# Causal attention layers: the four weighed sums of a turn stand in slots 9, 13, 2 and 5 instead of 13, 13, 5 and 5

## The diff under test

Only the causal table changes; the same numbers stand in the full layer's table already. The four numbers are the slots of groups 0, 1, 2 and 3. Groups 0 and 1 stand in the turn in which their first heads are taken, groups 2 and 3 in the one after.

```diff
 SLOTS = {
     "max": (0, 1, 2, 3, 4, 6, 7, 8, 9, 10, 11, 12),
-    "weigh": (13, 13, 5, 5),
+    "weigh": (9, 13, 2, 5),
     "turn_max": None, "turn_max_now": 14, "turn_x": 4, "project_v": 5, "project_qk": 6, "turn_out": 7, "stack_k": 10, "turn_norm": 12, "stack_q": 12,
     "project_out": 15,
```

## The computation

```python
energy = einsum('nqhd,nkhd->nqkh', q, k)                   # full, head size 4
out = einsum('nqkh,nkhd->nqhd', softmax(energy / sqrt(8)), v)
...
scores = einsum('bqhd,bkhd->bhqk', q, k) / sqrt(8)         # causal, head size 8, twice
scores = where(causal, scores, lowest)
out = einsum('bhqk,bkhd->bqhd', softmax(scores), v)
...
x = layernorm(x + ffn(x))                                  # experts, after each block's attention
```

## The kernel as it stood

| | |
|---|---|
| time, median of 3 runs | 1548.14 us (1547.28 to 1550.44) |
| the profiled execution: time | 1544.62 us |
| the profiled execution: span | 1542.9 us |
| TensorE (PE) busy | 1331.5 us, 86% |
| VectorE (DVE) busy | 1092.6 us, 71% |
| ScalarE (ACT) busy | 873.9 us, 57% |
| GpSimd (POOL) busy | 609.9 us, 40% |
| weighed sums, first causal layer | 1024 products, from 340.3 to 631.8 us |
| weighed sums, second causal layer | 1024 products, from 922.5 to 1205.7 us |

### Profiler output for the unedited kernel

How to read it: one execution, slowest core, us unless ns; L and a number is a source line. 1 busy time by engine, 2 the same in 40 slices (tenths; PEclk the granted TensorE clock), 3 DMA queues, 4 the chain that set the end, 5 groups by cost and what they waited for, 6 DMA issues and landing times. The chain is left out here.

```text
span 1542.9 us, 31014 instructions
## 1 busy us (share of the span) xinstructions
PE 1331.5 (86%) x9379; PEld 980.2 (64%) x9441; DVE 1092.6 (71%) x2509; ACT 873.9 (57%) x1702; POOL 609.9 (40%) x1169
## 2 busy tenths in 40 slices
PE   4899999989999999449999279999999379999997
PEld 2677777667777777336776157777777256666664
DVE  2788878756787777449999167777775177777775
ACT  1577777766776666337777046666666333333331
POOL 5011111235677777734433637777764200000000
PEclk9999999999999999769999589999999689999999
DMA  6343332122222221134443322222210300001000
GB/s 208 92 132 96 99 103 71 42 49 49 56 63 62 61 57 48 38 101 129 151 140 110 102 65 59 64 63 63 62 43 22 124 24 1 21 28 34 16 14 14
DMA packets 113935, 107.12 MB, mean 69 GB/s; under 512 B 21328, under 2 KB 93712, under 8 KB 113552
## 3 DMA queue, kind: packets, MB, share of 16 engines
q1 hardware_dynamic: 105600, 89.89, 21.1%
q0 software_dynamic: 4672, 11.54, 2.4%
q10 hardware_dynamic: 3536, 4.15, 0.8%
HBM read 47.20 MB, written 37.36 MB: 55 GB/s over the span
## 5 line engine op out<-in xcount | busy, mean ns | idle before, releaser
L988 DVE TENSOR_REDUCE ab_neg_max<-ab_ps_max 128x2 f32<-128x512 f32 (+1 forms) x448 | 298.0, 686 | 102.4 <-PE ab_ps_max L679 63.4
L858 ACT ACTIVATE ab_probs<-ab_ps_exp 128x512 f32<-128x512 f32 (+1 forms) x512 | 270.9, 543 | 133.0 <-PE ab_ps_exp L661 67.9
L679 PE MATMUL ab_ps_max<-k_blocks,ab_q_stack 128*128 128x512 f32 x448 | 216.5, 486 | 26.7 <-DMA k_blocks<-ab_k_stack 15.5
L661 PE MATMUL ab_ps_exp<-ab_q_shift,k_blocks 128*128 128x256 f32 x768 | 202.5, 321 | 0.4 <-ACT ab_probs L858 0.4
L1563 ACT ACTIVATE e_hidden<-e_ps_h 128x512 f32<-128x512 f32 (+1 forms) x104 | 62.1, 597 | 180.6 <-PE e_ps_h L1449 158.1
L988 DVE TENSOR_REDUCE c_neg_max<-c_ps_max 128x2 f32<-128x512 f32 (+1 forms) x192 | 128.7, 685 | 49.9 <-remote 23.6
L661 PEld LDWEIGHTS ab_ps_exp<-ab_q_shift,k_blocks 128*128 128x128 f32 x768 | 144.9, 192 | 12.3 <-ACT ab_probs L858 1.4
L858 ACT ACTIVATE c_probs<-c_ps_exp 128x384 f32<-128x384 f32 x256 | 121.7, 490 | 54.0 <-PE c_ps_exp L659 50.7
L679 PEld LDWEIGHTS ab_ps_max<-k_blocks,ab_q_stack 128*128 128x128 f32 x448 | 86.4, 194 | 69.5 <-DVE ab_neg_max L988 45.8
L1426 POOL TENSOR_TENSOR e_rstd<-e_var_eps,e_neg_half 128x4 f32<-128x4 f32 x8 | 8.1, 1010 | 307.2 <-DVE e_var_eps L1642 307.2
L1477 PE MATMUL e_ps_y<-e_scaled,e_w_out 128*128 128x512 f32 (+1 forms) x208 | 107.4, 599 | 10.4 <-DVE e_scaled L1774 10.4
(11 more groups left out here) (339 smaller groups left out, 3515.8 us busy)
## 6 DMA issues: line engine op xcount, KB each, us to landing
routing_slots_x<-ab_zeros SPq DMA_DIRECT2D x64, 284.0 KB, 3.2
e_w_raw<-in_r_weights SPq DMA_DIRECT2D x23, 514.5 KB, 4.2
k_blocks<-ab_k_stack SPq DMA_DIRECT2D x64, 128.0 KB, 2.6
k_blocks<-c_k_stack SPq DMA_DIRECT2D x64, 128.0 KB, 2.5
e_x_in<-routing_slots_x SPq DMA_DIRECT2D x23, 256.0 KB, 2.6
routing_slots_y<-e_y_rows SPq DMA_DIRECT2D x23, 256.0 KB, 2.0
k_blocks<-ab_k_stack SPq DMA_DIRECT2D x128, 32.0 KB, 2.0
after_stage<-ab_y_out SPq DMA_DIRECT2D x32, 128.0 KB, 2.1
```

The lines of the kernel that those rows point to most:

```text
L661: ins = pe.matmul(bank[:, kt * S:kt * S + S], keys, m.q_shift[:, b.r, G, :], start=(kt == 0), stop=True, skip_group_check=True)
L679: ins = pe.matmul(bank, queries, blocks, start=True, stop=not causal, skip_group_check=True)
L858: act.activation(m.probs[:, h, 0:b.layer.EW], ps_exp[:, h % 2, 0:b.layer.EW], ACT.Exp, scale=SCALE).then_inc(exp_done, 1)
L988: dve.tensor_reduce(m.neg_max[:, qt, GH * G + heads.start:GH * G + heads.stop], ps_max[:, n % 2, :].rearrange("p (h k) -> p h k", h=nh), A ...
```

## Expected

TensorE was taken to bound the causal layers' turns. Entry 0.46 plus lost cover 0.64 less relief 0.42 gave about +0.7 us a turn; 30 turns give 21 us, so 1569 us, between 1556 and 1579 in 8 of 10 cases.

## On the chip

New time over old: 1.0179, so slower.

| | before | after |
|---|---|---|
| time, median | 1548.14 us (1546.59 to 1550.44, 5 runs) | 1575.13 us (1574.56 to 1580.61, 5 runs) |
| ratio, 95% interval | | 1.0179 (1.0160 to 1.0197) |
| profiled execution: time, span | 1544.62 us, 1542.9 us | 1578.21 us, 1576.5 us |
| PE busy | 1331.5 us | 1345.3 us |
| one turn, first causal layer, mean of 8 | 19.44 us | 20.20 us |

The account below looks back on a forecast made before the run.

Parts of the forecast that it names:

- Lost cover in slot 13: Before the turning of the maxima, one group comes 0.64 us earlier than two; TensorE's idle time grows from 0.33 to 0.97 us.
- Relief of 0.42 us: At slot 10, the 0.40 us wait for VectorE's reduction disappears behind the group now in slot 9; taken as 0.42 us.
- Entry cost of 0.23 us: Per split pair: two groups alone cost 1.76 us against 1.53 us together; two splits add 0.46 us a turn.
- slot 2 now delays both; I add nothing: In slot 5, POOL's masks end near the last group's start, but slot 2 delays both; nothing added.
- The strongest way to the other side: Slots 2 and 9 let VectorE and ScalarE run ahead, hiding entry cost; only 0.4 us relief left, 1536 us; faster 0.08.

Follow-up runs that it names:

- the second comparison: The changed kernel as it is, run again beside the short-mask kernel, against another set of runs of the kernel before: 1578.25 us, ratio 1.0207.

## Looking back

### Why it came out 27 us slower, and where the forecast was right and wrong

The main cause: in the causal layers TensorE runs its program in order and is nearly always at work, and half of each pair of groups was moved away from a place where it cost little. A turn is one sequence's share of the program, cut into slots 0 to 15; a group is the weighed sums of four heads, 16 products. In slot 13 the pair stood in front of the turning of the maxima, which waits for ScalarE's copy of the queries, and in slot 5 its first group stood in front of the second, which waits for GpSimd's last mask. Moving half of the pair out of slot 13 gained nothing, and out of slot 5 less than the half had taken; in slot 2, where nothing waits, the moved group costs its full time, 0.88 us a turn, and in slot 9 its time less a gap of 0.56 us that it fills.

This can be summed from steps between starts, from the last scores in front of the place (`L659`) to the first instruction behind it, in us, as means over eight turns:

| | first layer before | after | second layer before | after |
|---|---|---|---|---|
| slot 9 | 0.63 | 1.01 | 0.62 | 1.01 |
| slot 13 | 1.99 | 1.99 | 1.99 | 1.99 |
| slot 2 | 0.06 | 0.94 | 0.06 | 0.94 |
| slot 5 | 1.61 | 1.08 | 1.67 | 1.48 |
| sum | 4.29 | 5.02 | 4.34 | 5.42 |

That is +0.73 and +1.08 us a turn, against turns that are 0.76 and 0.87 us longer. In the second layer 0.21 us a turn is won back elsewhere; 0.07 us of it is in slot 10 and 0.06 us in slot 3, where the step behind the scores fell from 0.13 and 0.12 to 0.06 us.

Not all of the loss lies in the turns. From the first to the last addition to the queries, fifteen turns a layer, the changed kernel took 25.4 us longer in its first profile, where one turn met a granted clock of 0.57, and 21.9 us in its second. Behind the last addition, where the pipeline empties, another 6.2 and 6.7 us were lost. From there to the first addition of the second layer it took 294.4 us before and 297.4 and 297.9 us after, and from the second layer's last addition to the end 353.3 us before and 356.6 and 356.5 us after. Two things are seen there. Groups wait longer for their masks, the last one of the second layer 1.44 us where it was 0.66 us. And the granted clock falls a little sooner: in the 27 us behind the first layer's last addition its mean is 0.92 before and 0.84 and 0.85 after, and in the 25 us behind the second's 0.88 before and 0.85 after.

- *The direction and the size (about +0.7 us a turn, 30 turns, 21 us, 1569 us).* Right in direction and within the range; too small by 6 us, and in the second comparison, where the kernel was 30.5 us slower, by 9.5 us. That 30 turns made 21.9 us in the second profile is partly luck: waits for masks that were left out, a relief put too small and time won back elsewhere nearly cancel. What was missing in the total is mostly the 6 to 7 us where the pipeline empties, for which the forecast had no term.
- *Lost cover in slot 13: the wait for ScalarE's copy of the queries grows from 0.33 to 0.97 us.* Right: 0.98 us, and 7.9 us in eight turns instead of 2.7. ScalarE needs 3.4 us from the start of the copy of the keys to the start of that of the queries, in every one of the turns measured, before, after and with either half or the whole pair moved. With the whole pair behind the turning of the maxima the wait rose by 1.44 us a turn and the kernel took 50 us more. This is shown.
- *Relief of 0.42 us: the wait at slot 10 for VectorE's reduction goes when a group stands in front of it in slot 9.* The wait did go. With group 0 alone in slot 9 the waits for the reductions in the first layer vanished. But the gap was worth more than the idle time written beside it, 0.40 us: between starts it was 0.62 us where a usual step is 0.06 us, so 0.56 us. So group 0's move cost only 0.33 and 0.30 us a turn, 11 us in all, where the forecast's entry, cover and relief give 0.45 us a turn.
- *Entry cost of 0.23 us for each pair that is split.* Right in kind: a pair split by one head's scores, its groups in the same slot and the waits for other engines as before, took 0.35 and 0.38 us more a turn, 9 us in all. Part of it came from standing behind transposes there, and 0.05 and 0.14 us were waits for DMA; a lone group between scores takes 0.88 us net in slot 2, as forecast (0.94 less the usual 0.06), where half a pair had been 0.77. The Trainium skill, page "TensorEngine Tiling (Array Packing)", section "Key Properties", says that changing the tiling mode drains TensorE. The sums use 32 columns of the array and their neighbours 128, so the cost of 0.23 us a split is in line with it, but no run here shows the drain itself.
- *GpSimd's masks: "slot 2 now delays both; I add nothing".* This is the step that failed. The chain to be covered runs from the scores of head 15 in slot 3 over its exponential to the mask, and group 3 uses it in slot 5. Slot 2 stands in front of the whole chain and shortens nothing of it; the first group of the pair in slot 5 had covered its last part, and it was taken away. In the second layer the mask ends at 1029.79 us and the group starts at 1029.84 us, 0.41 us late; in the first layer the mask ends at 517.25 us and the group starts at 517.30 us, 0.15 us late. With a short last mask the changed kernel fell from 1578.25 to 1566.55 us, and the turn by 0.15 and 0.39 us. That is the same loss of cover as in slot 13, in a second place. Group 0 met its own mask in slot 9 as well: in five of the eight turns of the first layer it came some 0.25 us behind the scores instead of 0.15 us, and one of these has 0.18 us of waiting for the mask at its weight loads. The kernel before had a sign of it: the weight loads of group 3 in the second layer waited 0.21 us for the mask behind the pair's first group.
- *The strongest way to the other side (ScalarE runs ahead and copies the queries earlier, 1536 us).* It did not happen: the chain on ScalarE starts from TensorE's own stacked keys in slot 10, so it comes later as TensorE does.

The busy time in the profile misleads here. For the same products PE is busy 13.8 us more over the span, part of it at a lower clock, and 3.9 us more in the sixteen turns compared, while weight loading stands at 980.2 and 980.5 us over the span. The Trainium skill, page "Perfetto Trace Analysis", section "Identifying the Most-Contended Engine", says that matmul busy time is a poor measure of how close TensorE is to its limit and names the share of time spent loading weights as one of two better ones. The trace agrees in so far as the weight loads show that the work did not grow; its ends and gaps did.

Some things stay open. In the second layer 0.08 us a turn of the 0.21 us won back elsewhere was not traced. The short mask gained 10.8 us by the profiled spans; 9.8 us of it are placed, in the turns and behind the second layer's last addition. Where the pipeline empties, the share of the masks and that of the clock were not separated: with group 2 alone moved to slot 2 this part was 5.1 us, with group 0 alone moved to slot 9 it was 1.2 us, and with the whole pair of slot 13 behind the turning, it was 4.2 us.

### What to carry to other kernels

Before work is moved along the program of the engine that bounds a stage, look at the first instruction behind its old place: if that one starts when another engine's chain ends, moving the work away gains nothing there, and the new place pays in full. Look for every chain that ends within the time of the piece moved, not only for the waits that the profile lists for the matmuls: a wait behind the piece may have no row there until the piece is gone, and here only the weight loads of the kernel before showed it. Count the filling and emptying of a pipeline apart from its steady turns. Short products in another shape are best kept together.

### What the runs showed of the hardware that was not expected

- The idle time written beside a row understates a gap of TensorE. The wait for VectorE's reductions was written as 0.40 us; the step between starts was 0.62 us where an unhindered one is 0.06 us, so 0.56 us were to be had.
- What stands in front of a group of narrow products changes its cost: 0.15 us from the last scores to it, 0.34 us from two transposes to it, where scores follow the same transposes after 0.16 us.
- A short wait can be written beside the weight loads and not beside the matmuls that they serve: the group that started 0.15 us late in the first layer has 0.22 us of waiting for the mask at its weight loads, and none at its products.
